# Expert tiles of a vision tower on one Trainium2 core: the bias seed of each tile is written in two halves, each with its own semaphore

**Trace summary.** The page is one execution under the profiler, slowest core; times in us unless marked ns, Lnnn a source line. Parts: engine busy times, 40 slices in busy tenths (PEclk is TensorE's granted clock), DMA queues, the critical chain, the costliest instruction groups (busy, mean ns, idle before and its releaser), DMA issues. The chain is left out here.

```text
span 1482.2 us, 38071 instructions
## 1 busy us (share of the span) xinstructions
PE 1268.9 (86%) x13888; PEld 922.4 (62%) x13889; DVE 1009.9 (68%) x2057; ACT 790.8 (53%) x1518; POOL 490.7 (33%) x642
## 2 busy tenths in 40 slices
PE   5799999996866559999999999999841799999698
PEld 3577777774233337888788788888631444444476
DVE  4888888886876446777777777777659244444377
ACT  3355555553887534555555555555420466565365
POOL 2223333331626301221211212112114466666233
PEclk9899999997887788999999999999965799999799
DMA  7020200000000555333334343433327233334596
GB/s 307 2 87 2 87 2 2 2 2 2 0 1 1 152 118 142 94 94 98 94 104 113 98 118 98 121 94 94 98 95 298 69 135 131 134 127 133 174 249 182
DMA packets 176279, 146.55 MB, mean 99 GB/s; under 512 B 139904, under 2 KB 149248, under 8 KB 174976
## 3 DMA queue, kind: packets, MB, share of 16 engines
q1 hardware_dynamic: 165904, 115.15, 26.8%
q0 software_dynamic: 9216, 28.32, 5.6%
q10 hardware_dynamic: 1008, 0.98, 0.2%
HBM read 91.47 MB, written 52.95 MB: 97 GB/s over the span
## 5 line engine op out<-in xcount | busy, mean ns | idle before, releaser
L1224 POOL TENSOR_TENSOR normed<-probs,inv 128x512 f32<-128x512 f32 x64 | 66.7, 1043 | 431.8 <-DVE inv L1308 431.8
L1323 DVE TENSOR_TENSOR oT_lo<-ps_o,oT_hi 64x256 bf16<-64x256 f32 x256 | 107.9, 422 | 98.0 <-ACT oT_hi L1189 95.5
L85 PE MATMUL ps_p<-h1T_hi,wqkv_hi 128*128 128x256 bf16 x512 | 142.1, 278 | 7.9 <-DVE h1T_lo L1253 6.4
L86 PE MATMUL ps_p<-h1T_lo,wqkv_hi 128*128 128x256 bf16 x512 | 141.4, 276 | 0.0
L87 PE MATMUL ps_p<-h1T_hi,wqkv_lo 128*128 128x256 bf16 x512 | 141.3, 276 | 0.0
L1144 ACT COPY qkv<-ps_p 64x512 f32<-64x512 f32 x128 | 73.6, 576 | 89.2 <-PE ps_p L87 88.5
L1783 ACT COPY ps_eu<-bias_e 128x1024 f32 x72 | 73.1, 1017 | 89.7 <-DVE g L1820 81.3
L1859 PE MATMUL ps_eu<-we_hi,xT_hi 128*128 x288 | 110.8, 385 | 5.6 <-issue 2.8
L1189 ACT CAST oT_hi<-ps_o 64x256 bf16<-64x256 f32 x256 | 93.9, 367 | 39.7 <-PE ps_o L1447 37.5
L1859 PE MATMUL ps_eu<-we_lo,xT_hi 128*128 x288 | 110.2, 383 | 0.0
L1859 PE MATMUL ps_eu<-we_hi,xT_lo 128*128 x288 | 110.2, 383 | 0.0
(11 more groups left out here) (287 smaller groups left out, 3734.6 us busy)
## 6 DMA issues: line engine op xcount, KB each, us to landing
value_rows<-v_tok SPq DMA_DIRECT2D x128, 128.0 KB, 2.5
v_in<-value_rows SPq DMA_DIRECT2D x32, 512.0 KB, 4.1
pair_g<-gated_rows SPq DMA_DIRECT2D x32, 512.0 KB, 4.7
patches<-patches_in SPq DMA_DIRECT2D x3, 3072.0 KB, 10.6
ew_f<-we_in SPq DMA_DIRECT2D x16, 512.0 KB, 4.3
expert_weights<-ew_hi SPq DMA_DIRECT2D x17, 256.0 KB, 2.0
expert_weights<-ew_lo SPq DMA_DIRECT2D x17, 256.0 KB, 2.4
qkv<-fold_in SPq DMA_DIRECT2D x2, 2048.0 KB, 18.4
```

The lines of the kernel that those rows point to most:

```text
L85: nc.tensor.matmul(out, sh, mh, start=first and k == 0, stop=False)
L86: nc.tensor.matmul(out, sh, ml, start=False, stop=False)
L1323: ins = nc.vector.tensor_tensor(lo[q, pp], src[64 * pp:64 * pp + 64, ip], hi[q, pp], ALU.subtract)
```

**Starting point.**

- time, median of 3 runs: 1481.16 us (1481.09 to 1482.08)
- the profiled execution's own time: 1483.96 us
- its span in the trace: 1482.2 us
- busy share of the span: PE, DVE, ACT, POOL: 86%, 68%, 53%, 33%
- the seed, L1783, 128x1024: 72 times, mean 1017 ns
- first and last start of a seed: 1158.3 and 1374.6 us
- granted TensorE clock, 1180 to 1380 us: 1.00

**Reference program.**

```python
for e in range(E):                                   # E = 8 experts, H = 512
    h = jnp.einsum('btd,hd->bth', x, W1[e]) + b1[e]  # 2H = 1024 columns
    a, b = jnp.split(h, 2, axis=-1)
    g = a * jax.nn.sigmoid(b)
    eo = jnp.einsum('bth,dh->btd', g, Wo) + bo
    out = out + eo * comb[..., e:e + 1]              # comb: the two shares of a token
```

**Change tried.** The seed of a tile becomes two copies of 512 columns, each with a semaphore. The half `b` for tile i+2 follows the sigmoid of tile i, and waits for that sigmoid instead of for `g`. The half `a` waits for `g` of tile i, as the whole seed did. Both go through `wait_apart`, which puts a `nop` that cannot be fused behind the wait, and each calls `bias`, which has the `value_load` of the expert, as an argument of its copy. TensorE waits for the seed of `b` ahead of the six matmuls of `b`, and for the seed of `a` ahead of those of `a`.

```diff
-                def seed(i, u):
+                def bias(i, half):
 
                     e = act.value_load(G["owner"][0:1, bass.ds(i, 1)], min_val=0, max_val=EXPERTS - 1)
-                    wait(act, s["m_g"], i - 1)
-                    nc.scalar.copy(ps_u[u][:, :, :].rearrange("p half n -> p (half n)"),
-                                   G["bias"][:, bass.ds(e * (2 * FF), 2 * FF)]).then_inc(s["m_seeded"], 1)
+                    return G["bias"][:, bass.ds(e * (2 * FF) + half * FF, FF)]
+
+                def seed_b(i, u):
+
+                    wait_apart(act, s["m_sig"], i - 1)
+                    nc.scalar.copy(ps_u[u][:, 1, :], bias(i, 1)).then_inc(s["m_seeded_b"], 1)
+
+                def seed_a(i, u):
+
+                    wait_apart(act, s["m_g"], i - 1)
+                    nc.scalar.copy(ps_u[u][:, 0, :], bias(i, 0)).then_inc(s["m_seeded_a"], 1)
 
                 def step(i, place, four):
+                    if on(i - 1, N - 2):
+                        seed_a(i + 1, 1 - place % 2)
                     if on(i + 1, N):
                         high(i + 1, 1 - place % 2)
                     wait(act, s["m_up_b"], i + 1)
                     wait(act, s["m_g"], i)
                     nc.scalar.activation(sig[:, :], ps_u[place % 2][:, 1, :], ACT.Sigmoid).then_inc(s["m_sig"], 1)
                     if on(i + 2, N):
-                        seed(i + 2, place % 2)
+                        seed_b(i + 2, place % 2)
 
                 act.wait_ge(s["m_opened"], 1)
-                seed(0, 0)
-                seed(1, 1)
+                for u in range(2):
+                    seed_b(u, u)
+                    seed_a(u, u)
                 high(0, 0)
...
-                    wait(pe, s["m_seeded"], i + 1)
+                    wait(pe, s["m_seeded_b"], i + 1)
                     up(i, u, e, 1, ps_u[u][:, 1, :]).then_inc(s["m_up_b"], 1)
                     if on(i + 1, N):
                         transposes(i + 1, (place + 1) % 4, four if place < 3 else four + 1)
+                    wait(pe, s["m_seeded_a"], i + 1)
                     up(i, u, e, 0, ps_u[u][:, 0, :]).then_inc(s["m_up_a"], 1)
```

More of the change, by code:

```diff
@@ L1741, in slot_tiles @@
             "m_x_in0", "m_x_in1", "m_x_in2", "m_x_in3", "m_xT_done", "m_xT_hi", "m_xT_lo",
-            "m_up_b", "m_up_a", "m_seeded", "m_sig", "m_g", "m_total", "m_opened", "m_g_out0", "m_g_out1", "m_g_out2",
+            "m_up_b", "m_up_a", "m_seeded_b", "m_seeded_a", "m_sig", "m_g", "m_total", "m_opened", "m_g_out0", "m_g_out1", "m_g_out2",
             "m_g_out3")}
```

**Effect.** Change in run time: +1.2%.

The changed kernel took 1500.57 us (median of 4 runs, 1498.77 to 1501.57) against 1481.62 us of the kernel before in the same series: ratio 1.012, 95% interval 1.0104 to 1.0137. It is slower by 19 us, where the prediction's sum had 3.6 us. The span of the profiled execution grew from 1482.2 to 1497.8 us.

The account below looks back on a forecast made before the run. The prediction took a 5.93 us ring over two tiles to bound the expert stage, TensorE close behind. Saving 0.43 and losing 0.5 to 0.6 added 3.6 us over 72 tiles, giving 1485.0 us, range 1478.0 to 1490.0.

Parts of the forecast that it names:

- the prediction's sum: Expert stage: 0.43 us gained, 0.5 to 0.6 lost, about 0.1 us longer for two tiles, 3.6 us over 72 tiles.
- the direction: Whole kernel: slower by over 0.2% had a chance of 0.55, within 0.2% 0.28, faster by over 0.2% 0.17.
- the ring over g: Expert stage, matmuls through g, seed and high part to matmuls two tiles later: about 0.05 us longer per tile.
- the ring over two tiles: Expert stage, the same chain through g: 5.93 us for two tiles, 2.97 each, against TensorE's 2.82 alone.
- the price of a read in it: Expert's number read behind the wait for g: about 0.5 us, with nop and address 0.5 to 0.6.
- the shorter copy: Seed copy after g: 512 columns instead of 1024, about 0.59 us instead of 1.02, saving 0.43.
- the step that failed: ScalarE: the copy of b, with its own read, fits into a wait of 1.33 us and adds nothing.
- The other side: Expert stage: reads overlap the waits, each tile gains 0.15 us, total 1471 us; faster by over 0.2% had chance 0.17.

**Why the prediction was wrong.**

**Main cause of the outcome.** The change is slower because it moved the read of the expert's number, which ScalarE's sequencer does for each bias copy, behind the semaphore waits. ScalarE then stands idle for 0.78 to 1.13 us between a sigmoid and the copy of b, and what follows in its program order comes later: a tile takes 3.21 us on average where it took 2.98, and the one in four with the loop's branch between its two copies 3.69. With nothing changed but both reads ahead of their waits, the kernel took 1473.0 us instead of 1500.57 us, and each tile 2.84 us.

**Right: the direction, and a part of why.** The prediction saw that `bias` is evaluated as an argument, after the wait, and that the halved copy would save less than the read costs. In the changed kernel a load for the copy of b starts 0.15 to 0.22 us after the end of its sigmoid (1240 to 1275 us), not during it. Before, all 70 loads for a seed after 1165 us started while another instruction of ScalarE was running, as the one at 1294.5 during a copy of 1.02 us; in the kernel before with its read put behind the wait for g, none did. The Trainium skill, "Perfetto Trace Analysis", section "Per-engine timelines", has an engine instruction wait in a queue while the sequencer goes on, and a sequencer-only instruction hold the sequencer through its semaphore wait; the traces agree. But the cause that the prediction gave for the slower time, the ring over g (from a tile's matmuls over its g, the seed and the high part to the matmuls two tiles later), is the smaller part of it: with only the read of b put ahead of its wait, which leaves that ring alone, the kernel took 1487.97 us, 5 more than the kernel before in that series (1482.73), where the change cost 19.

**Right: the ring over two tiles and the price of a read in it.** The prediction added 5.93 us for two tiles, less 0.43 for the shorter copy, plus 0.5 to 0.6 for the read behind g. With this ring alone left, the copy of a started 0.71 us after the end of g instead of 0.12, a read of 0.59; the sum is 3.05 us a tile, the trace shows 3.05, and the time was 3 us from the forecast of 1485.0.

**Wrong: the step that failed.** The prediction said that the copy of b with its own read fits into ScalarE's wait for g, 1.33 us in one tile, and so put it at nothing. It does not fit: in the changed kernel the copy of b starts 0.78 to 1.13 us after the sigmoid and lasts 0.59 us, 1.4 to 1.7 us in all. The 1.33 us was also the longer one of two alternating tiles; the next seed in the trace of before had waited only 0.99 us:

```profile
1296.60 1.02 ACT L1783 COPY ps_eu<-bias_e 128x1024 f32 x1 [0.99 <-DVE g L1820]
```

By the prediction's own prices, 0.5 to 0.6 for a read and 0.59 for the copy, 1.1 to 1.2 us had to go into that: less than 1.33, but more than 0.99. The read was also longer than its price, because the load took 533 to 562 ns in three tiles of four and not 275; at 1292.4 the whole read lasted 0.8 us. And the prediction gave the slot to the copy, although it is the sequencer that is busy: the read for a cannot start before the copy of b has been issued. In the tile at 1292 us, g had ended at 1293.11 and the copy of b was issued at 1293.38, so the second read, behind the branch, began at 1293.9 and the copy of a started at 1294.54, 1.43 us after g instead of the 0.7 of the sum.

**What that made of the time.** In the ordinary tiles the ring over g was replaced by one that does not contain g at all: sigmoid 0.60, idle for the read 1.07, copy of b to copy of a 0.70, to the high part 0.52, to the next sigmoid 0.26, 3.15 us. Once in four, where the branch stands between the copies, the tile took 3.69 us, and there 0.7 of the 1.1 us lie by which four tiles grew. With only the read of a put ahead of its wait the kernel took 1491.7 us, 3.10 us a tile: the tile behind the branch stayed at 3.61, the others took 2.87 to 3.06. With only the read of b put ahead it took 1487.97 us, 3.05 us a tile, by the ring over g. Neither undoes the loss, and both together gain 9.7 us on the kernel before: both rings lie above TensorE's 2.8 us a tile, and each read holds one of them up.

**The other side, as the prediction had it.** It priced the case in which the reads overlap the waits at 1471 us, with TensorE's 2.82 us a tile as the floor. The kernel with both reads ahead is that case, and took 1473.0 us at 2.84 us a tile. The split itself gains; it was the place of its reads in the program that cost the time.

**What to carry to other kernels.**

A number that is read from SBUF for an address belongs ahead of the wait of the instruction that uses it, in program order: a helper that reads inside an argument list moves that work behind the wait unseen, here 0.6 us and more each time. When work is moved into an engine's idle time, add up what its sequencer does as well as what the engine does, and take the shortest idle gap of the alternating ones, not the one at hand. After shortening one ring, list what else is close behind it: in the kernel before, the ring over two tiles gave 2.97 us a tile, TensorE alone 2.82, and the ring from g over seed, high part and sigmoid to the next g at most 2.81. The copy of b with its read closed a further ring, through ScalarE alone, that was in no list.

**What the runs showed of the hardware.**

The load of one number into a register of ScalarE's sequencer had no fixed duration. Of the 22 loads in the changed kernel between 1240 and 1275 us, 14 took 274 to 286 ns and eight 533 to 562 ns. All eight overlapped VectorE's product g, which reads PSUM and SBUF; three others that g overlapped as well stayed at 275 ns. Over the whole expert stage 55 of the 144 loads took over 400 ns, and 53 of these overlapped g, as did 17 of the shorter ones. With only the read of b put ahead of its wait no load overlapped g, and 142 of 144 were short. The traces show the two together, and no run tested the cause. The price of a read is not the load alone: with the register arithmetic (152 ns), the check (18 ns) and the steps between them, a read behind the wait for g, with the nop, cost 0.59 and 0.66 us. Behind the sigmoid the copy of b started 0.78 to 1.13 us late, against 0.18 us with its read ahead.
